# Normalized tile moved behind the numerators, and the row of maxima written by a transfer

**Profiler page.** One profiled execution on the slowest core, in us unless ns is written; L12 is line 12 of the kernel. 1 busy time (PEld: TensorE's weight loads), 2 busy tenths in 40 slices (PEclk: granted clock), 3 DMA queues, 4 the chain that ended last, 5 costly groups with the idle time before them and its releaser, 6 DMA issues.

```text
span 695.4 us, 13521 instructions
## 1 busy us (share of the span) xinstructions
PE 642.0 (92%) x3968; PEld 502.7 (72%) x3968; DVE 545.2 (78%) x949; ACT 384.5 (55%) x580; POOL 281.7 (41%) x372
## 2 busy tenths in 40 slices
PE   3699888888888879999999999999999999999997
PEld 2455445444444443799889999999999999999996
DVE  6468678777676666487788998989989989986797
ACT  4577666666676656331546556556465565563320
POOL 5568666666566632100433243343444442411000
PEclk9799999999998889899999999999999999999999
DMA  3546645333343311003689999999999999973892
GB/s 107 172 144 213 187 138 167 115 113 112 118 121 109 113 47 61 16 1 126 197 243 306 291 290 288 299 296 290 298 276 306 283 301 286 286 240 114 294 371 92
DMA packets 88067, 136.07 MB, mean 196 GB/s; under 512 B 10872, under 2 KB 48248, under 8 KB 88032
## 3 DMA queue, kind: packets, MB, share of 16 engines
q1 hardware_dynamic: 80672, 111.53, 52.6%
q0 software_dynamic: 7360, 24.12, 10.5%
HBM read 99.70 MB, written 20.97 MB: 174 GB/s over the span
## 4 chain that ended last, share of the span: by engine, by line
PE 56%; DVE 5%; issue 1%; ACT 1%; POOL 0%; ACTq 0%; DVEq 0%; POOLq 0%
PE ps_h L1664 11%; PE ps_h L1665 11%; PE ps_h L1666 11%; PE ps_y L1684 6%; PE ps_y L1685 6%; PE ps_y L1686 6%; PE ps_o L775 1%; DVE x L1528 1%; PE ps_r L1709 1%; DVE g_f L1342 1%; PE ps_d L794 1%; DVE x L1373 1%; PE ps_r L1742 0%; DVE g_lo L1351 0%; PE ps_l L1699 0%
## 5 line engine op out<-in xcount | busy, mean ns | idle before, releaser
L1664 PE MATMUL ps_h<-x_hi,w_hi 128*128 128x256 f32 x744 | 210.3, 283 | 0.6 <-DVE g_f L1342 0.4
L1665 PE MATMUL ps_h<-x_lo,w_hi 128*128 128x256 f32 x744 | 209.7, 282 | 0.0
L1666 PE MATMUL ps_h<-x_hi,w_lo 128*128 128x256 f32 x744 | 208.8, 281 | 0.0
L1664 PEld LDWEIGHTS ps_h<-x_hi,w_hi 128*128 128x128 f32 x744 | 133.9, 180 | 4.9 <-issue 3.1
L1665 PEld LDWEIGHTS ps_h<-x_lo,w_hi 128*128 128x128 f32 x744 | 133.7, 180 | 1.4
L1666 PEld LDWEIGHTS ps_h<-x_hi,w_lo 128*128 128x128 f32 x744 | 134.5, 181 | 0.0
L602 DVE TENSOR_REDUCE qmax<-ps_max 128x1 fp32r<-128x512 f32 x128 | 84.4, 681 | 60.7 <-PE ps_max L734 59.4
L1140 POOL DMA_INDIRECT ys<-y_sb,slots_out x46 | 53.5, 1163 | 98.7 <-ACT y_sb L1251 86.2
L86 DVE TENSOR_TENSOR w_lo<-w_f,w_hi 128x1408 fp32r<-128x1408 f32 x48 | 75.7, 1617 | 2.1 <-ACT w_hi L75 1.3
L1684 PE MATMUL ps_y<-w_hi,g_hi 128*128 128x512 f32 x186 | 74.8, 402 | 1.0 <-DVE g_lo L1351 0.9
L734 PE MATMUL ps_max<-k_hl,q_hi 128*128 128x512 f32 x128 | 54.9, 453 | 20.0 <-POOL k_hl L376 11.7
(11 more groups left out here) (185 smaller groups left out, 1222.7 us busy)
## 6 DMA issues: line engine op xcount, KB each, us to landing
w_f<-in_L_ffn_w_dram SPq DMA_DIRECT2D x46, 704.0 KB, 4.6
w_f<-in_L_ffn_w_dram SPq DMA_DIRECT2D x23, 512.0 KB
xt<-x_rows SPq DMA_DIRECT2D x176, 64.0 KB
xd<-in_x_dram SPq DMA_DIRECT2D x64, 128.0 KB, 2.6
kd<-in_ctx_dram SPq DMA_DIRECT2D x64, 128.0 KB, 2.7
w_f<-in_L_ffn_w_dram SPq DMA_DIRECT2D x23, 192.0 KB
k_rows<-in_ctx_dram SPq DMA_DIRECT2D x64, 64.0 KB, 2.0
x<-in_x_dram SPq DMA_DIRECT2D x8, 512.0 KB, 3.7
```

The costliest lines, as they stand in the source:

```text
L1664: nc.tensor.matmul(acc, hi[:, c, cols], x_hi[b][:, c, :], start=c == 0, stop=False)
L1665: nc.tensor.matmul(acc, hi[:, c, cols], x_lo[b][:, c, :], start=False, stop=False)
L1666: last = nc.tensor.matmul(acc, lo[:, c, cols], x_hi[b][:, c, :], start=False, stop=c == KC - 1)
```

**Starting point.**

| | us |
|---|---|
| median of three runs | 697.53 |
| profiled execution, own time | 697.14 |
| profiled execution, span | 695.4 |
| TensorE busy, whole span | 642.0 (92%) |
| VectorE busy | 545.2 (78%) |
| ScalarE busy | 384.5 (55%) |
| GpSimd busy | 281.7 (41%) |
| TensorE busy, 180 to 200 us | 17.66 of 20 |
| ScalarE busy, 180 to 200 us | 14.44 of 20 |

**Computes.**

```python
def attention(x, ctx, k_length):                 # x + attention(layernorm(x), ctx, ctx)
    qh, kh = layernorm(x).reshape(4, 8, 64, 512), ctx.reshape(4, 8, 64, 512)
    s = log(k_length) / (8 * log(20))
    w = softmax(s * einsum('bhdq,bhdk->bhqk', qh, kh), axis=-1)
    return einsum('bhqk,bhdk->bhdq', w, kh).reshape(4, 512, 512)
x = x + attention(x, ctx, k_length)
x = x + experts(layernorm(x))                    # gate, top 2 of 8 experts and a shared one
```

**Change tried.**

`neg_ident`, `spread_row` and the ScalarE copy go. `max_row` now starts a transfer on ScalarE's queue that writes the 128 x 4 maxima straight into row 64 of `q_lo`, 512 values; so that they fall in order, `max_scores` takes the queries with a stride of four, chunk `c` being queries `c, c+4, ...`. The sign moves to the row of `k_h1`, which becomes -1. `scores_low` waits for the landing, and `take_max` for the landing of two heads earlier before it writes `qmax` again. `tile_norm` moves from the end of ScalarE's first step of a pair to its second, right behind `numerators`; for the last pair it stays.

```diff
@@ -138,7 +138,6 @@
     x_blocks = [sb(f"x_blocks{p}", [P, 4, P]) for p in range(2)]
     x_turned = sb("x_turned", [P, KC, P])
     gate_sb = sb("gate_sb", [E, L])
-    neg_ident = sb("neg_ident", [P, P], F32R)
     zeros_f = sb("zeros_f", [P, L])
     stats = [sb(f"stats{p}", [P, 6]) for p in range(2)]
     mv_both = sb("mv_both", [P, 2, 2])
@@ -187,8 +186,7 @@
     klo_made = sem("klo_made")
     max_ready = sem("max_ready")
     max_taken = sem("max_taken")
-    row_ready = sem("row_ready")
-    row_made = sem("row_made")
+    row_landed = [sem(f"max_row_landed{p}") for p in range(2)]
     v_made = sem("v_made")
     s_ready = sem("s_ready")
     exp_done = sem("exp_done")
@@ -463,8 +461,11 @@
             nc.scalar.activation(k_h1[p][0:DH, :], kd[p][0:DH, :], ACT.Copy).then_inc(kh1_made, 1)
 
         def max_row(i, p):
-            act.wait_ge(row_ready, 2 * i + p + 1)
-            nc.scalar.activation(q_lo[p][DH:DH + 1, :], ps_max[0:1, 1, :], ACT.Copy).then_inc(row_made, 1)
+            if not isinstance(i, int) or i >= 1:
+                act.wait_ge(s_ready, 2 * (2 * i + p - 1))
+            act.wait_ge(max_taken, 4 * (2 * i + p) + 4)
+            nc.scalar.dma_start(q_lo[p][DH:DH + 1, :].bitcast(F32).rearrange("o (r c) -> o r c", c=KC),
+                                qmax[p][:, :].bitcast(F32)).then_inc(row_landed[p], 16)
 
         def exponents(i, p, b):
             if not isinstance(i, int) or i >= 2:
@@ -501,6 +502,8 @@
 
             if p and within(i, p, -3):
                 numerators(i - 1)
+            if p and within(i, p, -7):
+                tile_norm(i - 3, 1 - b)
             prepared = (i + 1, 1) if p == 0 else (i + 2, 0)
             if within(i, p, 3):
                 keys_high(*prepared)
@@ -510,7 +513,7 @@
                 queries_high(*prepared)
             if within(i, p, 2):
                 max_row(i + 1, p)
-            if p == 0 and within(i, p, -6):
+            if isinstance(i, int) and i == NT - 1:
                 tile_norm(i - 3, 1 - b)
             if p and within(i, p, -9):
                 tile_copy(i - 4)
@@ -559,15 +562,15 @@
             nc.vector.tensor_copy(k_h1[p][DH:96, :], zeros_f[DH:96, :]).then_inc(consts_made, 1)
         dve.wait_ge(consts_made, 4)
         for p in range(2):
-            nc.vector.tensor_scalar(k_h1[p][DH:DH + 1, :], zeros_f[DH:DH + 1, :], 1.0, None,
+            nc.vector.tensor_scalar(k_h1[p][DH:DH + 1, :], zeros_f[DH:DH + 1, :], -1.0, None,
                                     ALU.add).then_inc(consts_made, 1)
         dve.wait_ge(ident_made, 1)
         nc.vector.tensor_reduce(gate_sum[:, :], ident[:, :].rearrange("p (c e) -> p e c", c=KC)[:, 0:E, :], AX.X, ALU.add)
         halves = ident[:, :].rearrange("p (a b c) -> p a b c", a=2, b=2)
         for b in range(2):
-            nc.vector.tensor_tensor(half_sum[:, :].rearrange("p (a b c) -> p a b c", a=2, b=2)[:, :, b, :],
-                                    halves[:, :, 0, :], halves[:, :, 1, :], ALU.add)
-        nc.vector.tensor_scalar(neg_ident[:, :], ident[:, :], -1.0, None, ALU.mult).then_inc(consts_made, 1)
+            last = nc.vector.tensor_tensor(half_sum[:, :].rearrange("p (a b c) -> p a b c", a=2, b=2)[:, :, b, :],
+                                           halves[:, :, 0, :], halves[:, :, 1, :], ALU.add)
+        last.then_inc(consts_made, 1)
 
         def head_stats(i, p):
             dve.wait_ge(x_landed[p], 32 * (i + 1))
@@ -599,6 +602,8 @@
 
         def take_max(i, p, c):
             dve.wait_ge(max_ready, 4 * (2 * i + p) + c + 1)
+            if c == 0 and (not isinstance(i, int) or i >= 1):
+                dve.wait_ge(row_landed[p], 16 * i)
             nc.vector.tensor_reduce(qmax[p][:, c:c + 1], ps_max[:, c % 2, :], AX.X, ALU.max).then_inc(max_taken, 1)
 
         def turn_sums(i):
@@ -729,18 +734,8 @@
                 pe.wait_ge(qhi_made, 2 * i + p + 1)
             if c >= 2 or p or not isinstance(i, int) or i >= 1:
                 pe.wait_ge(max_taken, 4 * (2 * i + p) + c - 1)
-            if c == 1 and (p or not isinstance(i, int) or i >= 1):
-                pe.wait_ge(row_made, 2 * i + p)
-            nc.tensor.matmul(ps_max[:, c % 2, :], q_hi[p][:, bass.ts(c, P)], k_hl[p][:, :], start=True,
+            nc.tensor.matmul(ps_max[:, c % 2, :], q_hi[p][:, c:L:KC], k_hl[p][:, :], start=True,
                              stop=True).then_inc(max_ready, 1)
-
-        def spread_row(i, p):
-
-            pe.wait_ge(max_taken, 4 * (2 * i + p) + 4)
-            for c in range(KC):
-                last = nc.tensor.matmul(ps_max[0:1, 1, bass.ts(c, P)], qmax[p][:, c:c + 1], neg_ident[:, :], start=True,
-                                        stop=True)
-            last.then_inc(row_ready, 1)
 
         def chunk_keys(k, c, rows):
             return k[0:rows, c:L:KC]
@@ -754,7 +749,7 @@
 
         def scores_low(i, p):
 
-            pe.wait_ge(row_made, 2 * i + p + 1)
+            pe.wait_ge(row_landed[p], 16 * (i + 1))
             pe.wait_ge(kh1_made, 2 * i + p + 1)
             pe.wait_ge(qlo_made, 2 * i + p + 1)
             for c in range(KC):
@@ -818,8 +813,6 @@
                 weigh_values(*weighed, 2 * (1 - p))
                 weigh_values(*weighed, 2 * (1 - p) + 1)
                 sum_up(*weighed, 1 - p)
-            if within(i, p, 2):
-                spread_row(i + 1, p)
 
         pe.wait_ge(ident_made, 1)
         pe.wait_ge(consts_made, 7)
@@ -832,14 +825,12 @@
         last.then_inc(gate_turned, 1)
         max_scores(0, 0, 2)
         max_scores(0, 0, 3)
-        spread_row(0, 0)
         max_scores(0, 1, 0)
         scores_high(0, 0)
         max_scores(0, 1, 1)
         scores_low(0, 0)
         max_scores(0, 1, 2)
         max_scores(0, 1, 3)
-        spread_row(0, 1)
         for i in range(4):
             step(i, 0, i % 2)
             step(i, 1, i % 2)
@@ -856,7 +847,7 @@
         keep["pe"] = {"add_halves": add_halves}
 
     keep["heads"] = NH
-    keep["done"] = {"row": row_made, "k_low": klo_made, "q_low": qlo_made, "weighed": pv_done, "numer": numer_made,
+    keep["done"] = {"max": max_taken, "k_low": klo_made, "q_low": qlo_made, "weighed": pv_done, "numer": numer_made,
                     "recip": recip_made, "x_hat": xhat_made, "xt": xt_made, "xn": xhat_stored, "xn_last": last_stored, "pad": pad_stored,
                     "high": whi_made, "low": wlo_made}
     keep["x_hat"] = x_hat
@@ -1746,7 +1737,7 @@
         def at(s, G):
             return isinstance(s, int) and s == G - NA
 
-        pe.wait_ge(first["row"], NH)
+        pe.wait_ge(first["max"], 4 * NH)
         turn_tile(0, 2)
         logits(0)
         keep["pe"]["add_halves"](NT - 1)
```

**Estimate beforehand.** Attention pairs were taken as bound by a loop of ScalarE, GpSimd and the next queries. A late row (+5 and +7 us), less perhaps 2 us, gave +10 us, taken down slightly to 707 us, range 696 to 719 us.

**After the run.** Faster: a run takes 1.7% less time than it did.

The changed kernel takes 685.44 us (median of four runs, 684.07 to 686.16) against 697.48 us in the same comparison (696.67 to 697.91). The ratio is 0.9826, 95% interval 0.9808 to 0.9845: faster by 12 us, where 707 us, slower, was forecast.

What follows compares the result with a forecast made beforehand.

Steps and rivals of the forecast that it cites:

- Pairs of about 15.1 us in the steady stretch: Attention, about the first 285 us: heads go in pairs of about 15.1 us, TensorE standing 2.34 us before the weighted values.
- The loop shortens by about 0.5 us a pair, not by 2.3: ScalarE and GpSimd in attention: only the numerator copy (0.57 us) leaves the wait, so each pair gains about 0.5 us.
- the sum of +10 us: Whole kernel: +5 us in later pairs and +7 us in early steps for a late row, less perhaps 2 us.
- Issued 0.5 us earlier, at 194.2, it lands 0.3 to 0.5 us late: Steady attention pairs: the transferred row of maxima lands after the low score products need it, +5 us over some 13 pairs.
- About +0.9 us on each of some eight steps: First pairs, steps of 6.3 us set by TensorE: the row lands late there and at the start, +7 us.
- 2.0 to 2.2 us for the row: Transfer of the row of maxima: estimated time from issue to landing, mostly latency, beside 1.9 to 2.2 us for 64 KB.
- Weight pieces give back perhaps 2 us: ScalarE in attention: pieces of weights no longer stand between tile and numerators, giving back perhaps 2 us.
- TensorE loses eight short products a pair: TensorE in attention: eight short products a pair go, about 0.4 us a head.
- The way to the other side: Row landing within 1.6 us: early steps lose some 4 us, 13 pairs gain about 0.6 each; 693 us; chance of faster 0.17.

**Why the prediction was wrong.**

The kernel became 12 us faster (697.5 to 685.4 us) where 707 us was forecast. The main cause: the tile moved behind the numerators frees TensorE from a wait of about 2 us a pair, behind which its clock fell to the lower of its two levels (1.2 against 2.4 GHz), and the fall cost about 1.5 us a pair. The move alone brought the kernel to 680.6 us; the kernel before, with nothing moved but that wait filled with unused products, to 685.1 us, its granted clock from 75 to 240 us going from 0.92 to 1.00.

- **"Pairs of about 15.1 us in the steady stretch": wrong.** The forecast took one pair of heads as the rule. Of the ten pairs between 74 and 238 us, eight take 16.5 to 16.9 us. The one pair that was read was an exception, in which the clock did not fall after the wait (weighted values and sums in 2.87 us; in an ordinary pair 4.5 us). The granted clock over that stretch, 0.92, would have shown it.
- **"The loop shortens by about 0.5 us a pair, not by 2.3": the loop right, its price wrong.** The forecast gave the move little, since only the numerator copy leaves the wait for GpSimd. ScalarE does go on waiting for GpSimd ahead of the tile, and key copy, exponents and queries stay behind it. With the clock held in both, a pair goes from 15.3 to 14.4 us while parts of the experts' weights are still being split in between (the first six pairs), and from 15.1 to 14.6 us after that: 0.5 to 0.9 us. Even the forecast 0.5 us, some 6 us over 13 pairs, did not enter the sum of +10 us. What was left out is the clock, 1.3 to 1.5 us more. The pair went from 16.6 to 14.4 us by the move, 2.2 us. The Trainium skill, "TensorE: Matmul & The Clock Gate", section "The HAM clock gate", says that the throttled state is the default and activity releases it. The runs agree with that: products that nobody reads, in the place of the wait, kept the clock up.
- **"Issued 0.5 us earlier, at 194.2, it lands 0.3 to 0.5 us late": wrong, and this step turned the sign.** The late row of maxima was +12 us (5 for the later pairs, 7 for the early steps) in a sum of +10 us. The issue of its transfer was put where the instruction stands on ScalarE, behind the exponents and copies. It goes out as soon as the maxima are there, in one pair at 189.10 (the last maximum is done at 189.07), with the exponents running until 190.09 and the key copy ahead of it starting at 190.68. It lands a median of 2.3 us later, ahead of its use in nearly every step (two waits for it from 75 to 240 us, 1.8 us in all). With the issue made to wait until that copy had ended, the kernel took 705.2 us, TensorE waited 17.8 us for the row in the same stretch, and the first steps grew from 6.3 to between 7.3 and 9.3 us. So a late row would have been dear, dearer than forecast (20 us against the changed kernel, forecast 12, though that issue was also some 0.5 us later than the forecast one); but the row was not late.
- **"About +0.9 us on each of some eight steps": did not happen.** The early steps take 6.3 us before and after, since there too the transfer goes out early and lands in time. They became no shorter either, although four products are gone. The trace points to the loads of the queries as weights, which take 0.31 us with a stride of four where they took 0.19 us; no run changed these alone.
- **"2.0 to 2.2 us for the row" from issue to landing: about right.** The median is 2.3 us in the changed kernel and 1.9 us with the late issue, the longest 5.2 us in both.
- **"Weight pieces give back perhaps 2 us": about right in size.** The 0.9 against 0.5 us a pair above, over six pairs, is 2.4 us; no run takes the pieces apart from the rest.
- **"TensorE loses eight short products a pair": taken for a small gain; on top of the move the new way of the row is a loss.** With the transfer alone, the tile left where it was, the kernel takes 696.8 against 697.6 us (ratio 0.998). On top of the move the transfer costs 4.8 us (685.4 against 680.6 us). In the five pairs behind the weight pieces TensorE reaches its next wait, for the queries behind the tile, sooner and stands 1.9 to 2.4 us there where it stood 1.7 to 1.9 us. Its clock falls after four of the five stands, with the move alone after two: four low products in 1.91 us and not 1.10 us, pairs of 16.2 us. Unused products in that wait brought the changed kernel to 681.3 us with pairs of 14.7 to 15.0 us, so the clock makes up some 4 of these 5 us (by the spans of the same executions 3.2 of 3.8 us; the rest of the 5 us lies outside the span). That the longer stand is what makes it fall more often is not shown: it fell after one of 1.72 us and held after one of 2.13 us.
- **The way to the other side was given as 693 us, if the row landed within 1.6 us of its issue.** It took 2.3 us; the time went below 693 us by the clock and the early issue, which that way did not contain.

Open: why the pairs with weight pieces keep the clock in the changed kernel. VectorE is busy 18.9 of 20 us there (120 to 140 us) and 12.9 from 180 to 200 us, so TensorE may run later, and in the pair looked at it stands only 0.5 us; that is read from the trace and was not tried. Why the clock stayed up in two of ten pairs of the kernel before, after a wait as long, is open too, and so is why it fell in one execution and held in another after the same instructions (granted clock 0.66 and 1.00 from 79.3 to 83.0 us).

**What to carry to other kernels.**

Before a wait of TensorE is priced from one period of a loop, compare several: where the same products take 0.6 us in one and 1.05 us in another, the wait costs its own length and the slow work behind it. Taking short work from an engine that then stands longer can cost time; look at where it will stand next. In these runs a transfer issued from the busy ScalarE's queue went out when its waits were met, not when the work ahead of it was done, so look for its issue time in its semaphores and in a trace. And a run that lands near a forecast does not bear out its sum: compare term by term.

**What the runs showed of the hardware.**

- The clock fell within 1 us of the end of a stand of 1.77 us (92.67 us in the kernel before), and did not fall after one of 2.34 us (191.13 us in the same run). In the changed kernel it was down after one of 2.41 us (183.23 us; granted clock 0.64 to 188 us) and up after one of 2.13 us (199.37 us; 1.00 to 204 us).
- With 1.94 us of products of ones and zeros in the wait of each pair, the granted clock was 1.00 from 75 to 240 us, and 0.92 without them.
- ScalarE's queue issued a transfer 1.6 us ahead of the start of a copy that stands before it in program order.
- A row of 128 pieces of 16 bytes within on-chip memory took 1.9 us at the least from issue to landing, 2.3 us in the median, no less than 64 KB (2.0 to 2.2 us). With the late issue the median was 1.9 us.
- Weight loads of 128 columns (the queries, fp32r) took 0.188 us from contiguous columns and 0.310 us with a stride of four.
